# Two-layer mixture block: the weight splits of the 16-head attention cut into four pieces on GpSimd, and the expert round re-ordered

## The chip, the cores and the metric

The kernel runs on one core of one Trainium2 chip. The metric is the device time of one launch in microseconds, lower is better. The engines are TensorE (PE in the rows, its weight loads PEld), VectorE (DVE), ScalarE (ACT), GpSimd (POOL) and the DMA queues that SyncE (SP) and GpSimd issue. Each engine runs its own instructions in the order in which they are written, and the engines meet only at semaphores.

## The reference

`x` is 16 tiles of 128 rows of 128 numbers, `ctx` is 16 x 128 rows of 96. `ln` is a layer norm without weights. Four residual steps follow one another:

```
x = x + attention(ln(x), ctx)           # 1 head of 128, scores over the 128 rows of the same tile
x = x + experts0(ln(x))                 # softmax gate, top 2 of 8 experts, relu, hidden 256
x = x + attention16(ln(x), ctx)         # 16 heads of 64: q = x Wq, k = ctx Wk, v = ctx Wv, softmax, out Wo + bo
x = x + experts1(ln(x))                 # gate: selu(x wi + bi) wo + bo, 128 outputs, top 2 of these 128;
                                        # only picks below 8 name an expert; selu experts of hidden 512
```

In `experts1` a row takes part only where one of its two largest gate outputs has an index below 8, so few rows do.

## The kernel before

The 16 tiles stay in on-chip memory (`xs`) from the first load to the last store. The order of every engine's work is written out by hand, one block per engine; there is no planner. Waits are on semaphores. `chain.link(instruction)` makes an engine wait for its own instruction before it goes on, which is how one engine orders a write and a later read of the same buffer.

**Stage C, the chunks of the first expert layer.** Rows of 12 of the 16 tiles have been written to DRAM grouped by expert. A loop over `CH` = 31 chunks of 128 rows handles them, one chunk a turn. For chunk c: SP loads the rows (`xload`), PE transposes them (`transpose_chunk`, L780), VectorE copies the chunk's expert weights from `w1` into one of two buffers (`copy_w1`, L1723: 128 x 256 f32, both sides in on-chip memory) and the transposed rows out of the accumulator banks into one of two buffers (`copy_xT`, L1728), PE multiplies (`hidden_chunk`, 4 records: `ps<-xTc,w1c`), ScalarE applies relu, PE multiplies by the second weights (`output_chunk`, `ps<-w,hid`), ScalarE copies the result, and SP stores pairs of chunks to `yd`. PE's order in a turn is `transpose_chunk(c+2)`, `hidden_chunk(c+1)`, `output_chunk(c)`; after chunk 15 it also turns two tiles for the attention (`first_x`, L821). VectorE's order is `copy_w1(c+2)`, `copy_xT(c+2)`. `copy_w1(c)` waits until `hidden_chunk(c-2)` has used its buffer. `hidden_chunk(c)` waits for both copies of chunk c. Every eighth `copy_w1` (c = 0, 8, 16, 24) is preceded by eight register loads on VectorE. At c = 2, 6 and 18 VectorE also takes the moments of a tile (`moments`), GpSimd turns the variance into 1/sqrt (`power`, L497), and two turns later (c = 4, 8, 20) VectorE normalises (`scale`, L1568), waiting for it.

Beside this loop GpSimd prepares the 16-head attention. Its float32 products are made of two parts of reduced width, so each weight matrix is split: `split_weights(raw, hi, lo, done)` (L595 to L598) casts `raw` to `hi` (L597) and subtracts to get `lo` (L598). It is called for `wq1` (128 x 1024) before, and for `wk1` and `wv1` (96 x 1024 each) during the chunk loop, with the small `split_ctx(1)` (L606, L607, 96 x 256) between these two. After `wv1` GpSimd's next instruction is the `power` that serves c = 20.

**Stage D, the attention with 16 heads,** is a loop over the 16 tiles, written out, which begins on PE directly behind the last chunk (`first_q`).

**Stage E, the experts of the second layer.** Each row that takes part has a place among the 256 slots of a round (8 experts x 32 slots). `pick` (128 rows x 16 tiles x 256 slots, bf16, in four quarters) is the one-hot matrix of rows and slots; `make_pick(q)` (L1955, VectorE, 128 x 1024) writes a quarter. The number of rounds is read from the data; with these inputs it is one. The turn of the loop handles the slots of its round and then prepares the next round, whether or not there is one:

* PE: bias, `hidden`, `gather_weights` (it reads `pick`), `transpose_hidden`, `output(0)`, `output(1)`, `scatter(0)`, `scatter(1)` (96 multiplications that send the slots back to their rows, four banks `back_bank[q]`, each reported by `E_back` at the end of its quarter of `scatter(1)`), then `gather(q)` for the next round (12 multiplications each, from `pick`), then, after all four `E_x`, `transpose_pick(q)` (8 transposes each, L1172).
* VectorE: selu, slot weights (`wslot`), `split(0)`, `split(1)` (each result as three bf16 parts, L2022 to L2025, which `scatter` waits for), the new ranks (L2037, L2038), `make_pick(0..3)`, and the four additions of the banks into `xs` (L2044), each of which raises `E_x`.
* ScalarE: at the end of the turn `copy_pick(q)` (L1518) copies the transposed quarter from the accumulators. `transpose_pick(q)` for q = 2, 3 reuses the bank of q - 2 and waits for its copy. The banks of q = 1 and 3 are also `back_bank[2]`, so these wait for `E_x`.
* SP: stores each quarter of `xs` when its `E_x` is there.

Of the kernel before, what the change touches and what calls it, by code (L numbers as in the profile page):

```python
# [14 lines left out]
F32 = mybir.dt.float32  # L15
# [4 lines left out]
ALU = mybir.AluOpType  # L20
# [7 lines left out]
G = B // GT  # L28
N = GT * P
HEADS, DH = 16, 64  # L30
PAIRS = HEADS // 2
# [12 lines left out]
BIN = SLOTS // E8  # L44
# [11 lines left out]
def build(nc, x, ctxT, Wq0, bq0, Wk0, bk0, Wv0, bv0, Wg, W1, W2, Wq1, Wk1, Wv1, Wo1, bo1,  # L56
          gwi, gbi, gwo, gbo, ewi, ebi, ewo, ebo, out):
    with ExitStack() as stack:
# [5 lines left out]
        def sem(name):  # L64
            if name not in sems:
                sems[name] = stack.enter_context(nc.semaphore(name))
            return sems[name]
# [143 lines left out]
        rank, rankb = sb("rank", [P, B, E8]), sb("rankb", [P, B, E8], BF16)  # L211
# [104 lines left out]
        class Chain:  # L316
# [5 lines left out]
            def link(self, instruction, carried=False):  # L322

                self.n += 1
                instruction.then_inc(self.sem, 1)
                self.eng.wait_ge(self.sem, self.base + self.n)
                if carried and not isinstance(self.base, int):
                    carry_wait(self.eng)
# [128 lines left out]
        def _(pool):  # L457
# [90 lines left out]
            chain = Chain(pool, "pool")  # L548
# [45 lines left out]

            def split_weights(raw, hi, lo, done):  # L595

                chain.link(pool.tensor_copy(hi, raw))  # L597
                pool.tensor_tensor(lo, raw, hi.bitcast(F32), ALU.subtract).then_inc(sem(done), 1)  # L598

            def split_ctx(q):  # L600

# [61 lines left out]
        def _(pe):  # L663
# [462 lines left out]
            def gather(q, picked):  # L1126

                pe.wait_ge(sem("E_pick"), picked)
                if q == 0:
                    pe.wait_ge(sem("D_kept"), B)  # L1130
                for t in range(GT * q, GT * (q + 1)):
                    for k in range(3):
                        last = mm(xcb, xn3[:, k, t, :], pick[:, t, :], start=t == 0 and k == 0, stop=t == B - 1 and k == 2)
                if q == G - 1:
                    last.then_inc(sem("E_gx"), 1)
# [28 lines left out]
            def transpose_pick(c, q):  # L1164

                if not isinstance(c, int) or q >= 2:
                    pe.wait_ge(sem("E_pickT"), G * c + q - 1)
                bank = picked_bank[q % 2][:].rearrange("p t n -> p (t n)").bitcast(BF16)\
                    .rearrange("p (t h n) -> p t h n", t=GT, h=2)
                for t in range(GT):  # L1170
                    for h in range(2):
                        last = pe.transpose(bank[:, t, h, :], pick[:, GT * q + t, P * h:P * h + P], identb[:])  # L1172
                last.then_inc(sem("E_ptr"), 1)
# [22 lines left out]
            with pe.Fori(0, n_rounds) as c:  # L1196

                def hidden(h):
                    for j in range(HALF):
                        last = mm(hidden_bank[h][BIN * j:BIN * (j + 1), :, :], xc[:, P * h + BIN * j:P * h + BIN * (j + 1)],  # L1200
                                  ewis[:, HALF * h + j, :, :], start=False)
                    last.then_inc(sem("E_h"), 1)

                def transpose_hidden(h):
                    pe.wait_ge(sem("E_hid"), 2 * c + h + 1)
                    for f in range(F1):
                        last = pe.transpose(turned_bank[h][:, f, :], hh[h][:, P * f:P * (f + 1)], ident[:])
                    last.then_inc(sem("E_htr"), 1)

                def output(h):  # L1210
                    y = hidden_bank[h][:, 0, :]
                    mm(y, bin_of[:, h, :], ebos[:], stop=False)
                    pe.wait_ge(sem("E_hT"), 2 * c + h + 1)
                    for f in range(F1):
                        for j in range(HALF):
                            last = mm(y[BIN * j:BIN * (j + 1), :], hT[h][:, f, BIN * j:BIN * (j + 1)],
                                      ewos[:, HALF * h + j, f, :], start=False, stop=f == F1 - 1)
                    last.then_inc(sem("E_y"), 1)

                def scatter(h):  # L1220
                    pe.wait_ge(sem("E_y3"), 2 * c + h + 1)
                    for q in range(G):
                        bank = back_bank[q]
                        for t in range(GT):
                            for k in range(3):
                                last = mm(bank[:, t, :], pickT[:, GT * q + t, h, :], y3[:, k, h, :],
                                          start=h == 0 and t == 0 and k == 0, stop=h == 1 and t == GT - 1 and k == 2)
                        if h == 1:
                            last.then_inc(sem("E_back"), 1)

                hidden_bias(0)
                hidden_bias(1)
                pe.wait_ge(sem("E_xc"), c + 1)
                hidden(0)
                hidden(1)
                pe.wait_ge(sem("E_w3"), 1)
                gather_weights()
                pe.wait_ge(sem("D_glog"), G + 1)
                transpose_hidden(0)
                transpose_hidden(1)  # L1240
                output(0)
                output(1)
                pe.wait_ge(sem("E_pickT"), G * (c + 1))
                scatter(0)
                scatter(1)
                for q in range(G):
                    gather(q, G * (c + 1) + q + 1)
                pe.wait_ge(sem("E_x"), G * (c + 2))
                for q in range(G):
                    transpose_pick(c + 1, q)  # L1250


        @block.scalar
# [289 lines left out]
        def _(dve):  # L1543
# [407 lines left out]
            def make_pick(q):  # L1951

                out = pick[:, GT * q:GT * (q + 1), :].rearrange("p t (e s) -> p (t e) s", e=E8)
                slots = stretch(rankb[:, GT * q:GT * (q + 1), :].rearrange("p t e -> p (t e)").unsqueeze(2), 2, BIN)
                dve.tensor_tensor(out, stretch(iotab[:].unsqueeze(1), 1, GT * E8), slots, ALU.is_equal)\  # L1955
                    .then_inc(sem("E_pick"), 1)
# [50 lines left out]
            with dve.Fori(0, n_rounds) as c:  # L2007
                chain.loop(c, 2 + 2 + 2 * 3 + 2)
                dve.wait_ge(sem("E_gx"), c + 1)
                dve.tensor_copy(xc[:].rearrange("p (h n) -> p h n", h=2), ps[6][:, 0:2, :]).then_inc(sem("E_xc"), 1)  # L2010

                def selu(h):
                    dve.wait_ge(sem("E_e"), 2 * c + h + 1)
                    link(dve.tensor_scalar(ee[h], ee[h], SELU_ALPHA, -SELU_ALPHA, ALU.min, ALU.add))
                    dve.scalar_tensor_tensor(hh[h], hidden_bank[h][:].rearrange("p t n -> p (t n)"), 0.0, ee[h], ALU.max, ALU.add)\
                        .then_inc(sem("E_hid"), 1)

                def split(h):

                    y = hidden_bank[h][:, 0, :]  # L2020
                    dve.wait_ge(sem("E_y"), 2 * c + h + 1)
                    link(dve.tensor_scalar(y3[:, 0, h, :], y, wslot[:, h:h + 1], None, ALU.mult))  # L2022
                    link(dve.scalar_tensor_tensor(rest[:, h, :], y, wslot[:, h:h + 1], y3[:, 0, h, :], ALU.mult, ALU.subtract))
                    link(dve.tensor_copy(y3[:, 1, h, :], rest[:, h, :]))
                    dve.tensor_tensor(y3[:, 2, h, :], rest[:, h, :], y3[:, 1, h, :], ALU.subtract).then_inc(sem("E_y3"), 1)  # L2025

                selu(0)
                selu(1)
                dve.wait_ge(sem("E_gw"), c + 1)
                link(dve.tensor_tensor(wc3[:], ps[4][:, 0, 0:2 * 3 * E8].rearrange("p (h k e) -> p h k e", h=2, k=3),  # L2030
                                       stretch(in_bin[:].unsqueeze(2), 2, 3), ALU.mult))
                link(dve.tensor_reduce(wslot[:], wc3[:].rearrange("p h k e -> p h (k e)"), AX.X, ALU.add))
                split(0)
                split(1)

                dve.wait_ge(sem("E_ptr"), G * (c + 1))
                link(dve.tensor_scalar(rank[:], rank[:], -float(BIN), None, ALU.add))  # L2037
                link(dve.tensor_copy(rankb[:], rank[:]))  # L2038
                for q in range(G):
                    make_pick(q)  # L2040
                for q in range(G):
                    dve.wait_ge(sem("E_back"), G * c + q + 1)
                    xt = xs[:, GT * q:GT * (q + 1), :]
                    dve.tensor_tensor(xt, back_bank[q][:], xt, ALU.add).then_inc(sem("E_x"), 1)  # L2044
            chain.end(0)


# [35 lines left out]
```

## Time and profile before

| what | value |
| --- | --- |
| median of 3 runs | 414.21 us (414.21 to 414.25) |
| the profiled execution's own time | 416.24 us |
| its span | 414.5 us |
| busy PE, DVE, ACT, POOL | 371.4, 305.0, 252.1, 159.3 us |
| chunk loop on PE | 92.9 to 129.5 us |
| 16-head attention | 129.6 to about 350 us |
| turn of the expert loop | from 389.5 us to the end |

The shares of busy time say only that PE is the fullest engine. The chain of waits (each step back from the last instruction to whatever released it) says which engine's delay is a delay of the whole, and the timelines say what a single instruction took. A VectorE or GpSimd instruction whose duration is above that of its twins was held up inside, which no idle time shows.

### The profile page before, as it was taken

How to read it: one execution, taken by the hardware profiler on the slowest of the kernel's cores; microseconds unless marked ns; L12 is line 12 of the kernel's file. 1: busy time of each engine (PE TensorE's matmuls, PEld its weight loads, DVE VectorE, ACT ScalarE, POOL GpSimd, SP SyncE). 2: the span in 40 equal slices, each digit the busy share in tenths (PEclk: the TensorE clock that was granted, in tenths of full speed). 3: DMA queues.
4: the chain of work that ended last, by engine and by line, in shares of the span. 5: the costliest groups of instructions: out<-in, count | busy, mean ns of one | idle time of the engine just before them, and what ended most of it. 6: DMA issues, size and time to landing. Idle time of an engine off the chain costs nothing.

```text
span 414.5 us, 9760 instructions
## 1 busy us (share of the span) xinstructions
PE 371.4 (90%) x3299; PEld 312.4 (75%) x3299; DVE 305.0 (74%) x891; ACT 252.1 (61%) x764; POOL 159.3 (38%) x252
## 2 busy tenths in 40 slices
PE   2969897989899799999999999999999898997897
PEld 1656776958798688888888888888888675677586
DVE  3368945746852788888888888898887876779573
ACT  1655573244466786768776876778676775860413
POOL 3274475672811423543265334642333126211200
PEclk9968998899999999999999999999999999999999
DMA  5940210133342000000000073000000000000003
GB/s 173 305 165 2 71 47 32 40 114 99 102 111 73 21 8 25 13 14 13 14 22 16 7 287 152 16 12 4 1 2 2 0 2 2 2 0 2 0 4 101
DMA packets 20831, 21.48 MB, mean 52 GB/s; under 512 B 2952, under 2 KB 18416, under 8 KB 20272
## 3 DMA queue, kind: packets, MB, share of 16 engines
q1 hardware_dynamic: 19248, 17.73, 13.8%
q0 software_dynamic: 1536, 3.15, 2.6%
q8 instruction: 27, 0.44, 0.4%
q14 instruction: 20, 0.16, 0.1%
HBM read 15.17 MB, written 5.70 MB: 50 GB/s over the span
## 4 chain that ended last, share of the span: by engine, by line
PE 65%; ACT 13%; DVE 12%; issue 7%; DMA 2%; SPq 1%; POOL 1%; DVEq 0%; ACTq 0%
PE ps L665 54%; ACT pb L1425 9%; PE ps L932 6%; DVE qk L1871 1%; DVE qk L1955 1%; SPq L356 1%; ACT xng L1308 1%; DMA bv0r<-in_bv 1%; PE ps L726 1%; DVE xs L1623 1%; DVE xs L1751 1%; DMA xload<-xd 1%; PE ps L780 1%; ACT pb L1277 1%; DVE xng L1568 1%
## 5 line engine op out<-in xcount | busy, mean ns | idle before, releaser
L1425 ACT ACTIVATE pb<-ps,nmax 128x128 f32<-128x128 f32 x256 | 78.5, 395 | 1.8 <-DVE nmax L1839 1.8
L497 POOL TENSOR_TENSOR rstd<-var,neghalf 128x4 f32<-128x4 f32 x25 | 25.9, 1037 | 133.4 <-DVE var L1562 133.4
L1839 DVE TENSOR_REDUCE nmax<-ps 128x4 f32<-128x512 f32 x64 | 41.3, 686 | 10.1 <-PE ps L665 10.1
L1862 DVE TENSOR_TENSOR pb<-pb,psums 128x512 f32<-128x512 f32 x64 | 44.7, 698 | 2.2
L1417 ACT COPY pb<-ps 128x512 f32<-128x512 f32 x48 | 26.6, 589 | 29.4 <-PE ps L932 29.4
L665 PE MATMUL ps<-w,hid 128*128 128x128 f32 (+1 forms) x252 | 36.7, 287 | 0.6 <-issue 0.5
L665 PE MATMUL ps<-pb,v 128*64 128x128 f32 x512 | 35.0, 279 | 1.5 <-DVE pb L1846 1.4
L932 PE MATMUL ps<-ident,pb 128*128 128x128 f32 x256 | 35.2, 280 | 0.5 <-DVE pb L1862 0.5
L529 POOL DMA_INDIRECT shifted<-yd,topiD x24 | 27.0, 1124 | 20.1 <-DMA yd<-hid 14.3
L665 PEld LDWEIGHTS ps<-w,hid 128*128 128x128 f32 x252 | 33.1, 201 | 1.6 <-issue 1.2
L665 PEld LDWEIGHTS ps<-pb,v 128*64 128x64 f32 x512 | 27.4, 136 | 7.2 <-issue 3.5
L1425 ACT ACTIVATION_READ_ACCUMULATOR pb<-ps,nmax 128x1 f32 x128 | 32.1, 251 | 0.0
L665 PE MATMUL ps<-wo,headsT 128*128 128x128 f32 x256 | 31.3, 275 | 0.7 <-issue 0.7
L932 PEld LDWEIGHTS ps<-ident,pb 128*128 128x128 f32 x256 | 27.4, 141 | 5.3 <-DVE pb L1862 1.5
L665 PEld LDWEIGHTS ps<-wo,headsT 128*128 128x128 f32 x256 | 29.8, 192 | 0.9 <-issue 0.9
L1851 DVE TENSOR_REDUCE psums<-pb 128x4 f32<-128x512 f32 x32 | 21.9, 686 | 7.1 <-ACT pb L1425 6.6
L518 POOL DMA_INDIRECT xd<-xng,topiD x24 | 23.4, 975 | 8.8 <-issue 6.7
L1518 ACT COPY pb<-ps 128x1024 bf16<-128x1024 bf16 x8 | 7.6, 1023 | 28.0 <-PE ps L1172 28.0
L665 PE MATMUL ps<-qk 64*128 64x128 f32 x256 | 18.6, 284 | 4.6 <-ACT pb L1425 4.1
L1557 DVE BATCH_NORM_STATS2 stats<-xs 128x6 f32<-128x128 f32 x64 | 15.2, 283 | 9.3 <-DMA ctx_all<-in_ctxT 5.0
L665 PEld LDWEIGHTS ps<-qk 64*128 64x128 f32 x256 | 15.8, 187 | 7.7 <-issue 6.7
L665 PE MATMUL ps<-xTc,w1c 128*128 128x128 f32 x124 | 19.4, 279 | 2.3 <-DVE xTc L1728 2.3
(297 smaller groups left out, 951.4 us busy)
## 6 DMA issues: line engine op xcount, KB each, us to landing
w<-in_W SPq DMA_DIRECT2D x2, 1024.0 KB, 9.0
ewis<-in_ewi SPq DMA_DIRECT2D x1, 2048.0 KB
ewos<-in_ewo SPq DMA_DIRECT2D x1, 2048.0 KB
xload<-xd SPq DMA_DIRECT2D x31, 64.0 KB, 2.0
yd<-hid SPq DMA_DIRECT2D x15, 128.0 KB, 1.8
xs<-in_x SPq DMA_DIRECT2D x4, 256.0 KB, 6.2
out_x<-xs SPq DMA_DIRECT2D x4, 256.0 KB, 2.9
ctx_all<-in_ctxT SPq DMA_DIRECT2D x4, 192.0 KB, 7.8
```

The source lines that it names most:

```text
L497: pool.tensor_tensor(rstd[:], var[:], neghalf[:], ALU.pow).then_inc(sem("ln_rstd"), 1)
L518: pool.indirect_dma_start(xrows, bass.IndirectOffsetOnAxis(ap=slots[:, GT * g + t, k:k + 1], axis=0), xnB(g)[:, t, :], None).then_inc(sem( ...
L529: pool.indirect_dma_start(gathered[b % 2][:, k, :], None, yd.rearrange("c p d -> (c p) d"), bass.IndirectOffsetOnAxis(ap=yslots[:, b, k:k ...
L665: return pe.matmul(dst, lhsT, rhs, start=start, stop=stop)
L932: last = pe.transpose(ps[4 + a][:, h, :], prob[2 * u + a][:, h, :], ident[:])
L1417: act.copy(probT[2 * u + a][:], ps[4 + a][:]).then_inc(sem(f"C_pT{u}{a}"), 1)
L1425: last = act.activation(prob[2 * u + a][:, h, :], ps[2 + a][:, h, :], ACT.Exp, bias=nmax[2 * u + a][:, h:h + 1], accum_out=psums[2 * u + a ...
L1518: act.copy(pickT[:, GT * q:GT * (q + 1), :, :], bank).then_inc(sem("E_pickT"), 1)
L1557: last = dve.bn_stats(stats[:, t, :], src)
L1839: dve.tensor_reduce(nmax[2 * u + a][:], ps[2 + a][:], AX.X, ALU.max, negate=True)\
L1851: link(dve.tensor_reduce(psums[2 * u][:], prob[2 * u][:], AX.X, ALU.add))
L1862: dve.tensor_tensor(prob[k][:], prob[k][:], stretch(psums[k][:].unsqueeze(2), 2, P), ALU.mult)\
```

## The change

`split_weights` makes four pieces of 256 columns, each a cast, a wait for it, and a subtraction, in place of one cast and one subtraction of 1024 columns; the last subtraction raises the semaphore. This holds for `wq1`, `wk1` and `wv1`.

In the expert turn VectorE now makes the new ranks and `make_pick(0)` before `split(0)`, `make_pick(1)` and `make_pick(2)` after `split(1)`, then the four additions, then `make_pick(3)`. PE, after `scatter(1)`, does `gather(0)`, `transpose_pick(0)`, `gather(1)`, `gather(2)`, waits for all four `E_x`, and then does `transpose_pick(1)`, `transpose_pick(2)`, `gather(3)`, `transpose_pick(3)`.

```diff
             def split_weights(raw, hi, lo, done):
 
-                chain.link(pool.tensor_copy(hi, raw))
-                pool.tensor_tensor(lo, raw, hi.bitcast(F32), ALU.subtract).then_inc(sem(done), 1)
+                for i in range(0, PAIRS, 2):
+                    some = slice(i, i + 2)
+                    chain.link(pool.tensor_copy(hi[:, some, :], raw[:, some, :]))
+                    last = pool.tensor_tensor(lo[:, some, :], raw[:, some, :], hi[:, some, :].bitcast(F32), ALU.subtract)
+                last.then_inc(sem(done), 1)
...
                 scatter(0)
                 scatter(1)
-                for q in range(G):
-                    gather(q, G * (c + 1) + q + 1)
+                gather(0, G * (c + 1) + 1)
+                transpose_pick(c + 1, 0)
+                gather(1, G * (c + 1) + 2)
+                gather(2, G * (c + 1) + 3)
                 pe.wait_ge(sem("E_x"), G * (c + 2))
-                for q in range(G):
-                    transpose_pick(c + 1, q)
+                transpose_pick(c + 1, 1)
+                transpose_pick(c + 1, 2)
+                gather(3, G * (c + 1) + 4)
+                transpose_pick(c + 1, 3)
...
-                split(0)
-                split(1)
-
                 dve.wait_ge(sem("E_ptr"), G * (c + 1))
                 link(dve.tensor_scalar(rank[:], rank[:], -float(BIN), None, ALU.add))
                 link(dve.tensor_copy(rankb[:], rank[:]))
-                for q in range(G):
-                    make_pick(q)
-                for q in range(G):
+                make_pick(0)
+                split(0)
+                split(1)
+
+                def add_back(q):
                     dve.wait_ge(sem("E_back"), G * c + q + 1)
                     xt = xs[:, GT * q:GT * (q + 1), :]
                     dve.tensor_tensor(xt, back_bank[q][:], xt, ALU.add).then_inc(sem("E_x"), 1)
 
+                make_pick(1)
+                make_pick(2)
+                add_back(0)
+                add_back(1)
+                add_back(2)
+                add_back(3)
+                make_pick(3)
```

## Rows read from the trace of the kernel before

**Rows 1.** The profile's page: span, and the chain that ended last by engine.

```profile
span 414.5 us, 9760 instructions
...
PE 65%; ACT 13%; DVE 12%; issue 7%; DMA 2%; SPq 1%; POOL 1%; DVEq 0%; ACTq 0%
```

**Rows 2.** The chain of waits, 84 to 146 us: start us, us, what.

```profile
107.44 0.88 issue
...
114.45 0.22 PE ps L821 x2
```

**Rows 3.** Timeline of VectorE: start us, us, engine, line, operation, [idle before].

```profile
106.38 2.02 DVE L1723 COPY w1c<-w 128x256 f32 x1 [0.21 <-PE ps L665]
...
109.51 1.08 DVE L1723 COPY w1c<-w 128x256 f32 x1 [0.51 <-PE ps L665]
...
110.72 2.31 DVE L1723 COPY w1c<-w 128x256 f32 x1
...
119.08 0.34 DVE L1568 TENSOR_SCALAR xn<-xs,mv,rstd 128x128 f32<-128x128 f32 x1
...
121.31 0.29 DVE L1723 COPY w1c<-w 128x256 f32 x1 [1.14 <-PE ps L665]
```

**Rows 4.** Timeline of GpSimd, the splits and the next power.

```profile
104.78 1.03 POOL L597 CAST wkh<-wk 96x1024 fp32r<-96x1024 f32 x1
105.90 2.35 POOL L598 TENSOR_TENSOR wkl<-wk,wkh 96x1024 fp32r<-96x1024 f32 x1
108.19 0.46 POOL L606 CAST ctxh<-ctxg 96x256 fp32r<-96x256 f32 x1
...
110.51 2.37 POOL L598 TENSOR_TENSOR wvl<-wv,wvh 96x1024 fp32r<-96x1024 f32 x1
117.91 1.05 POOL L497 TENSOR_TENSOR rstd<-var,neghalf 128x4 f32<-128x4 f32 x1 [5.02 <-DVE var L1562]
...
158.02 0.39 POOL L606 CAST ctxh<-ctxg 96x256 fp32r<-96x256 f32 x1
158.49 0.72 POOL L607 TENSOR_TENSOR ctxl<-ctxg,ctxh 96x256 fp32r<-96x256 f32 x1
```

**Rows 5.** Timeline of PE: the first multiplications of chunks 12, 17, 22, 23, 24.

```profile
106.62 0.61 PE L665 MATMUL ps<-xTc,w1c 128*128 128x128 f32 x4
...
114.61 0.61 PE L665 MATMUL ps<-xTc,w1c 128*128 128x128 f32 x4
...
119.67 0.61 PE L665 MATMUL ps<-xTc,w1c 128*128 128x128 f32 x4
...
120.67 0.61 PE L665 MATMUL ps<-xTc,w1c 128*128 128x128 f32 x4
...
121.86 0.71 PE L665 MATMUL ps<-xTc,w1c 128*128 128x128 f32 x4
```

**Rows 6.** Timeline of all engines, 392 us to the end.

```profile
397.77 0.35 DVE L2022 TENSOR_SCALAR y<-ps,wslot 128x128 bf16<-128x128 f32 x1 [1.93 <-PE ps L665]
...
399.24 5.52 PE L665 MATMUL ps<-y,pb 128*128 128x128 bf16 x96 [0.19 <-DVE y L2025]
...
400.37 0.22 DVE L2037 TENSOR_SCALAR rank<-rank 128x128 f32<-128x128 f32 x1
...
400.88 4.63 DVE L1955 TENSOR_TENSOR qk<-iotab,rankb 128x1024 bf16<-128x1024 bf16 x4
...
404.60 5.40 PE L665 MATMUL ps<-qk,w 128*128 128x256 bf16 x48
405.43 2.48 DVE L2044 TENSOR_TENSOR xs<-ps,xs 128x512 f32<-128x512 f32 x4
406.14 2.31 SPq L452 DMA_DIRECT2D out_x<-xs  x4
...
409.84 1.06 PE L1172 MATMUL ps<-identb,qk 128*128 128x128 bf16 x16
410.49 3.76 ACT L1518 COPY pb<-ps 128x1024 bf16<-128x1024 bf16 x4 [13.65 <-PE ps L1172]
```

## The prediction

> **What bounds the kernel now.** I read the page first, then the chain of waits in the two stretches that the change touches, then the timelines of single engines there. The page gives a span of 414.5 us and a chain that is PE for 65% and "issue" for 7% [rows 1]. PE is the engine to serve, so a stall counts only where PE stands in it. Two places matter.
>
> *Chunk loop.* In steady state a turn takes 1.00 us: the first multiplications of chunks 22 and 23 start at 119.67 and 120.67 [rows 5]. From chunk 12 (106.62) to chunk 17 (114.61) are five turns in 7.99 us. Five turns at 1.00 and the two tiles that PE turns for the attention (0.22 us, [rows 2]) are 5.22, so PE loses 7.99 - 5.22 = 2.77 us. The chain shows where: 0.88 us of "issue" at 107.44 [rows 2], one of two such pieces (the other is 1.20 us at 111.75), each followed by a VectorE copy. The VectorE timeline tells the cause. The weight copy L1723 takes 0.29 us undisturbed (121.31), but 2.02 us at 106.38, 1.08 at 109.51 and 2.31 at 110.72 [rows 3]. These end at 108.40, 110.59 and 113.03. GpSimd's long instructions end at 105.90 + 2.35 = 108.25, at about 110.43 (the cast of `wv1`, which starts 1.11 us ahead of 110.51), and at 110.51 + 2.37 = 112.88 [rows 4]. Each held copy ends 0.15 us behind a GpSimd instruction. So such a copy waits until the GpSimd instruction that is running has ended, and it gets in at that boundary although GpSimd goes on at once.
>
> *Expert turn.* At the end of the kernel PE does four `gather`s from 404.60, 5.24 us to the first transpose at 409.84 (1.31 us each), then 16 transposes; ScalarE copies four quarters from 410.49 to 414.25 [rows 6]. That is the end of the program. Nothing is computed from these copies, but the program is over only when they are. The third and fourth transposes wait for the first two copies, so the end is a row of four ScalarE copies behind the last `gather`.
>
> **Part 1, four pieces in each split.** *What a piece costs.* The same two instructions on 256 columns exist: the cast at 158.02, the subtraction at 158.49 [rows 4], so 0.47 us from start to start; the subtraction lasts 0.72, and GpSimd's next one starts about 0.05 us ahead of its end (108.25 against 108.19), so 0.67. A piece is 0.47 + 0.67 = 1.14, a split 4.56. Now a split is 1.12 + 2.29 = 3.41 [rows 4]. Each split grows by 1.15 us of GpSimd time. The split of `wq1` lies mostly ahead of the loop, and nothing on GpSimd is due behind it for microseconds; it now runs about 1.2 us into the first turns, at most 0.1 us on PE by the sum below.
>
> *What a held copy costs now.* The longest instruction is 0.72 us, so a copy is held at most 0.72 + 0.15 - 0.29 = 0.58 us, where it was 1.73 and 2.02. How much can a turn swallow? The copy for chunk c is released when `hidden_chunk(c-2)` is done, 0.76 us after that one's start (106.38 against a start of 105.62, one turn before 106.62). It needs 0.29, the copy of the rows 0.20 more behind it, and 0.05 to PE: 0.54 of the 1.24 us that are left till PE's turn. So 0.70 us are absorbed, and single pieces of 0.58 cost PE nothing. *The exception* is chunk 16, whose copy is preceded by eight register loads. At chunk 24 the same loads leave VectorE idle for 1.14 us ahead of the copy at 121.31, and PE's turn is 121.86 - 120.67 = 1.19, 0.19 late [rows 3, 5]. In the kernel before, these loads passed in the shadow of the long stall. Now chunk 16 pays 0.19 plus what a piece holds it (0 to 0.58). Pieces laid from 104.78 at 1.14 put its copy (due near 110.26) in a subtraction with about 0.25 us left. I take 0.45 us, bounds 0.2 and 0.8. Part 1 so frees 2.77 - 0.45 = 2.3 us on PE.
>
> *What is late next on GpSimd.* Its work from 104.78 is 4.56 + 1.21 + 4.56 = 10.33, ending at 115.1, and the copies that get in between push it. How much, one row shows: the cast of 256 columns at 108.19, behind such a copy, took 0.46 against 0.39 at 158.02 [rows 4], 0.07. Ten copies are 0.7, so GpSimd is free at 115.8. Its next `power` takes 1.05 and VectorE starts 0.12 later: 117.0. VectorE wants it at 119.08 - 2.3 = 116.8 [rows 3]. This covers almost exactly; the 0.2 us are within the 0.70 that a turn swallows. No loss, but no spare either.
>
> The Trainium skill ("SBUF — State Buffer", "Who interferes with whom") says that the ports which VectorE and GpSimd share are held for a whole instruction by whoever issues first, and that the other is fully blocked; this speaks against the change too, since GpSimd is then blocked by each whole copy. By it ten copies of 0.29 push GpSimd by 2.9 us instead of 0.7, `power` ends 2.2 us later, and after the 0.70 that are swallowed about 1.7 us are lost again. The 0.07 of the row is far less than 0.29, so I go by the row; the same loss stands below as a rival worked from rows.
>
> *Behind the loop.* `first_q` waits for the chunks and for two small copies, then scores and softmax follow without a DMA in the chain, so a shift is passed on whole. The row loads (`xload`) keep their distance in turns; the steady turns show that it suffices. One wait of 0.55 us for such a load falls at 101.3, ahead of the stretch; one more of that size is a bound of Part 1.
>
> **Part 2, the expert turn.** *VectorE.* Ranks and the first quarter of `pick` move ahead of `split(0)`, which starts at 397.77 after 1.93 us idle [rows 6], from 395.84. Ranks take 400.88 - 400.37 = 0.51 and a quarter (4.63 / 4) 1.16 to 1.23, together 1.74, so they end at 397.6, 0.15 us ahead of need. `split(0)` stays; if it didn't fit, everything behind would slip by the excess, at most 0.5 (bound). `split(1)` now ends at about 400.4; two quarters until 402.7. `scatter` runs from 399.24 to about 404.7; its second half reports banks at about 402.7, 403.3, 404.0, 404.7. The additions take 0.60 each (2.48 / 4) and end near 405.5, then the last quarter at 406.7.
>
> *PE.* `gather(0)` still starts at 404.60. Eight transposes take 0.48. Then: transposes 0 at 405.93, `gather(1)` 406.4, `gather(2)` 407.7, transposes 1 at 409.0 (`E_x` complete at 405.5), transposes 2 at 409.5 (the first copy done at 407.7), `gather(3)` 410.0 (its quarter done at 406.7), transposes 3 at 411.3. ScalarE starts 0.65 to 0.75 after a transpose group and takes 1.01: 412.05 to 413.06, while copy 1 (409.75) and copy 2 (410.7) are done before. The end moves from 414.25 to 413.06: 1.2 us saved, bounds 0.7 (`split(0)` pushed by 0.5) and 1.4 (a tighter pass from transpose to copy). All the work is still there; what goes is three ScalarE copies from behind PE's last step. The stores leave 2.6 us earlier than 406.14 and set nothing.
>
> **Sum.** 2.3 + 1.2 = 3.5 us. The span goes from 414.5 to 411.0. The profiled execution's own time is 416.24, 1.74 above its span and 2.0 above the median; I take the saving off the median: 414.21 - 3.5 = 410.7 us.
>
> **Rivals.** *A. GpSimd late.* Each piece waits longer for VectorE, or VectorE for it, and VectorE stands at its wait for `power` at c = 20. For it: the cover is nil, and thirteen copies meet pieces. Against: 0.07 per meeting. Part 1 falls to 0.5 to 1.3 us; at 0.6, 414.21 - 1.8 = 412.4. *B. Part 1 gives nothing*, because another wait (row loads) fills the gap: 414.21 - 1.2 = 413.0. Against: turns at 1.00 us with the same loads. *C. Slower: the copy doesn't get in between pieces.* The three held copies got in where one instruction followed another after 1 us or more; if GpSimd's shorter instructions follow one another with the ports kept, a copy waits for the rest of the whole split. From 105.4 to 109.3 that is 3.9 us, and near 4.3 in the second; less 0.7 each, 6.8 us against 2.77: 4.0 lost, 1.2 gained, 417.0. It decides once PE loses over 2.77 + 1.2 = 3.97 us in this stretch. Against it are the boundaries at 108.25, 110.43 and 112.88. *D. Only Part 1 lands*, the last copies being bound otherwise: 414.21 - 2.3 = 411.9.
>
> **How the numbers follow.** Forecast 0.66; A 0.14; D 0.08; B 0.07; C 0.05. The forecast's own bounds are 2.77 - 0.2 + 1.4 = 4.0 and 2.77 - 0.8 - 0.55 + 0.7 = 2.1 us saved, 410.2 to 412.1. With a little beyond the lower end and A and D inside, the range is 409.9 to 412.7; B and C stay out. A measurement of this kernel tells 0.2% (0.83 us) from no change. Faster by more: forecast, A, D and B, together 0.95, less what may come out smaller: 0.93. Within: 0.03. Slower: 0.04.
>
> **What would show it.** Right: in the changed profile no L1723 copy above 0.9 us; chunk 12 to chunk 17 on PE in 5.4 to 5.9 us; the `power` for c = 20 right behind the last subtraction; the attention starting 2.3 us earlier against the loop's start; `split(0)` waiting for PE, not for VectorE; the last L1518 copy about 1.2 us sooner counted from the end of `scatter`. Wrong: copies of 2 us and more (C), VectorE idle before L1568 (A), PE waiting for `xload` (B), or the end at something other than L1518 (D).

## The result and the profile after

| comparison | kernel before, median (range, runs) | changed kernel, median (range, runs) | ratio, 95% interval |
| --- | --- | --- | --- |
| the measured result | 414.55 (413.69 to 416.72, 16) | 413.27 (410.98 to 415.42, 16) | 0.9959 [0.9939, 0.9978] |
| repeated | 415.91 (414.14 to 419.32, 29) | 413.12 (411.97 to 415.08, 12) | 0.9930 [0.9904, 0.9956] |
| repeated | 415.71 (414.54 to 418.34, 17) | 412.94 (411.59 to 417.24, 12) | 0.9941 [0.9909, 0.9972] |

The change is faster, by 1.3 us in the first comparison of medians and by 2.8 in the two others; by the ratios of the table it is 1.7, 2.9 and 2.5 us. The forecast was 3.5 us less and 410.7 us (409.9 to 412.7). The measured 413.27 lies outside. The three runs known before the change spread over 0.04 us; larger samples spread over 3 to 6 us, of both kernels.

The profiled execution of the changed kernel took 415.42 us, the slowest of its 16 runs, with a span of 413.7 against 414.5 of before. Its line numbers are 2 to 7 above the old ones. The stretches, in us (a row each in the timelines of PE and ScalarE):

| stretch | before | changed | difference |
| --- | --- | --- | --- |
| to the first multiplication of chunk 0 | 93.57 | 92.71 | -0.86 |
| from there to the attention's (`ps<-xT,wqh`, first row at 130.06 and 127.45) | 36.49 | 34.74 | -1.75 |
| from there to the first `scatter` multiplication | 269.18 | 272.38 | +3.20 |
| from there to the end of the last copy L1518 / L1525 | 15.01 | 13.60 | -1.41 |

So both places gained (1.75 and 1.41, 3.16 together), and 3.20 us were lost in a stretch that the change does not touch.

*The held copies are gone.* VectorE's timeline of the changed kernel, its longest copies:

```profile
104.36 0.73 DVE L1730 COPY w1c<-w 128x256 f32 x1 [0.26 <-PE ps L668]
...
107.37 0.50 DVE L1730 COPY w1c<-w 128x256 f32 x1 [0.26 <-PE ps L668]
...
110.37 0.65 DVE L1730 COPY w1c<-w 128x256 f32 x1 [0.26 <-PE ps L668]
...
116.52 0.35 DVE L1575 TENSOR_SCALAR xn<-xs,mv,rstd 128x128 f32<-128x128 f32 x1
```

They answer to 1.08 to 2.31 us in [rows 3]. The last row is the `scale` of chunk 20 and has no idle time before it: VectorE did not wait for `power`. GpSimd's timeline shows why:

```profile
104.89 0.46 POOL L599 CAST wkh<-wk 96x256 fp32r<-96x256 f32 x1
105.42 0.81 POOL L600 TENSOR_TENSOR wkl<-wk,wkh 96x256 fp32r<-96x256 f32 x1
106.18 0.39 POOL L599 CAST wkh<-wk 96x256 fp32r<-96x256 f32 x1
106.66 0.72 POOL L600 TENSOR_TENSOR wkl<-wk,wkh 96x256 fp32r<-96x256 f32 x1
...
113.66 0.74 POOL L600 TENSOR_TENSOR wvl<-wv,wvh 96x256 fp32r<-96x256 f32 x1
115.44 1.05 POOL L497 TENSOR_TENSOR rstd<-var,neghalf 128x4 f32<-128x4 f32 x1 [1.04 <-DVE var L1569]
```

GpSimd was done at 114.40 and stood idle for 1.04 us until `power`, which waited for VectorE's `var`. A copy that got in between cost it 0.07 (0.46 against 0.39). Most of this 1.04 us is owed to the stall of PE that comes next: in the repeat without that stall it is 0.30 us.

*PE in the chunk loop*, chunks 12, 16, 17 and 18:

```profile
105.61 0.61 PE L668 MATMUL ps<-xTc,w1c 128*128 128x128 f32 x4
...
109.62 0.61 PE L668 MATMUL ps<-xTc,w1c 128*128 128x128 f32 x4
...
111.39 0.33 PE L783 MATMUL ps<-ident,xload 128*128 128x128 f32 x1 [0.50 <-DMA xload<-xd]
111.56 0.62 PE L668 MATMUL ps<-xTc,w1c 128*128 128x128 f32 x4
112.40 0.71 PE L668 MATMUL ps<-w,hid 128*128 x4 [0.22 <-issue]
...
113.05 0.61 PE L668 MATMUL ps<-xTc,w1c 128*128 128x128 f32 x4
```

Four turns of 1.00 us follow one another, where [rows 5] had 2.77 us of loss. But then PE waits for a row load, and behind it for its own register loads. The chain of waits names the load:

```profile
108.07 3.28 DMA xload<-xd
```

It took 3.28 us where the median landing is 2.0. From chunk 16 to 18 PE takes 3.43 us, where 2.22 would be free of waits (two turns of 1.00 and the two tiles): 1.21 us given back.

The load is the second of the pair for chunks 18 and 19, and `transpose_chunk(18)` waits for both. In the kernel before, SyncE sends this pair at 108.57, so the second load leaves about 0.5 us later, and PE takes chunk 18 at 114.50:

```profile
108.57 0.85 SPq L421 DMA_DIRECT2D xload<-xd  x2
...
114.50 0.27 PE L780 MATMUL ps<-ident,xload 128*128 128x128 f32 x1
```

That left it 5.4 us to land, with two held copies in between. In the changed kernel PE is ready for it at 110.73, 2.7 us behind 108.07.

*The attention.* The granted clock by stretches (start:end us, length, busy of each engine with counts, PEclk, DMA share, GB/s); 1.00 is 2.4 GHz, 0.50 is 1.2 GHz:

```profile
133.60:135.60 2.00, 0.45 (x4) 0.24 (x3) 1.32 (x4) 2.00 (x12) 0.00 (x0) 1.00 0.13 33
135.60:137.60 2.00, 1.72 (x16) 1.59 (x16) 1.18 (x3) 1.11 (x4) 0.00 (x0) 0.64 0.03 8
137.60:139.60 2.00, 2.00 (x11) 1.94 (x10) 1.76 (x5) 0.59 (x1) 0.00 (x0) 0.51 0.00 0
...
322.00:324.00 2.00, 1.44 (x24) 1.23 (x24) 1.90 (x5) 1.83 (x9) 0.00 (x0) 0.97 0.00 0
324.00:326.00 2.00, 2.00 (x16) 1.78 (x15) 1.14 (x3) 0.00 (x0) 0.00 (x0) 0.50 0.00 0
```

Two stretches ran at the lower clock, each behind one in which PE was busy for little (0.45 of 2.0 us; near 320, 0.88 of 2.0). In the profiled execution of before the clock was 1.00 all through the attention. Each cost 1.6 to 1.7 us, by the chain of waits: from the attention's start to the first long group of 44 multiplications it was 23.8 us, 22.2 before, and from that group to the last tile's `project_out` 188.3, 186.7 before. Together they are the 3.20 us, within 0.1.

*The expert turn:*

```profile
397.17 1.23 DVE L1962 TENSOR_TENSOR qk<-iotab,rankb 128x1024 bf16<-128x1024 bf16 x1
...
398.36 0.35 DVE L2029 TENSOR_SCALAR y<-ps,wslot 128x128 bf16<-128x128 f32 x1
...
399.83 5.52 PE L668 MATMUL ps<-y,pb 128*128 128x128 bf16 x96
...
403.38 2.70 DVE L2050 TENSOR_TENSOR xs<-ps,xs 128x512 f32<-128x512 f32 x4
...
411.77 0.61 PE L1175 MATMUL ps<-identb,qk 128*128 128x128 bf16 x8
412.42 1.01 ACT L1525 COPY pb<-ps 128x1024 bf16<-128x1024 bf16 x1 [0.28 <-PE ps L1175]
```

Against [rows 6], one ScalarE copy stands behind PE's last group of transposes, and the end is 13.60 us behind the start of `scatter`. The first quarter of `pick` ends just as `split(0)` starts, so nothing is left of the 0.15 us to spare; still `scatter` starts no later, 5.88 us behind the first selu instruction on VectorE (393.95) where it was 5.96 (393.28).

### The profile page after: what moved, and what is told of

It reads as the page before. It is cut to its first block, busy times and chain, and to the rows that moved or that the text cites. A ratio compares the mean times of both kernels' runs of the same rounds, so it can differ in the third digit from the quotient of the medians.

```text
span 413.7 us, 9778 instructions
## 1 busy us (share of the span) xinstructions
PE 371.6 (90%) x3299; PEld 312.7 (76%) x3299; DVE 302.3 (73%) x891; ACT 253.0 (61%) x764; POOL 162.0 (39%) x270
## 4 chain that ended last, share of the span: by engine, by line
PE 65%; DVE 13%; ACT 12%; issue 6%; DMA 2%; POOL 1%; SPq 0%; DVEq 0%; ACTq 0%; POOLq 0%
PE ps L668 55%; ACT pb L1432 9%; PE ps L935 7%; DVE xng L1575 1%; DVE stats L1564 1%; DVE qk L1878 1%; DVE xs L1630 1%; DVE qk L1962 1%; PE ps L783 1%; ACT xng L1315 1%; DMA xload<-xd 1%; PE ps L1175 1%; DVE xs L1758 1%; DMA xs<-in_x 1%; POOL rstd L497 1%
## 5 line engine op out<-in xcount | busy, mean ns | idle before, releaser
L935 PE MATMUL ps<-ident,pb 128*128 128x128 f32 x256 | 37.0, 289 | 0.5 <-DVE pb L1869 0.5
L935 PEld LDWEIGHTS ps<-ident,pb 128*128 128x128 f32 x256 | 28.9, 146 | 5.5 <-DVE pb L1869 1.5
L1525 ACT COPY pb<-ps 128x1024 bf16<-128x1024 bf16 x8 | 7.8, 1016 | 26.3 <-PE ps L1175 26.3
L668 PE MATMUL ps<-kT,qT 64*128 64x128 f32 x256 | 19.2, 290 | 3.0 <-ACT pb L1432 3.0
```

Of the source, the lines that this page charges most:

```text
L668: return pe.matmul(dst, lhsT, rhs, start=start, stop=stop)
L935: last = pe.transpose(ps[4 + a][:, h, :], prob[2 * u + a][:, h, :], ident[:])
L1525: act.copy(pickT[:, GT * q:GT * (q + 1), :, :], bank).then_inc(sem("E_pickT"), 1)
```

## The experiments

Each trace gives the loop (first multiplication of chunk 0 to the attention's), the attention with the gate (to the first `scatter`), and the turn (to the last copy). Each time is set against the kernel before in the same comparison; the ratio is the one that was measured with it and can differ from the ratio of the two medians by up to 0.003.

**1 and 2. Each part alone.** The kernel before with the pieces only, and with the re-ordered expert turn only; the diffs are the two parts of the change.

> The kernel before with the splits in four pieces and the old expert turn. Theory 1 (both parts work, the rest of the forecast went to row loads, register loads and the clock): the held weight copies of 1 to 2.3 us are gone (none above 0.9), chunk 12 to chunk 18 on PE takes 7.4 us with a row load waited for and 6.8 without (9.04 before), time 1.2 to 2.0 us under before. Rival (all of the measured gain is the expert turn's): within 0.5 us of before.

> The splits as before, the expert turn re-ordered. Theory 1: from the first scatter multiplication to the end of the last L1518-type copy 13.6 us, 15.0 before; time 1.2 to 1.4 us under before. Rival (the turn's gain is lost elsewhere, the gain is the pieces'): under 0.4 us.

| kernel | median us (range, runs) | ratio to before | loop | attention | turn |
| --- | --- | --- | --- | --- | --- |
| pieces only | 414.56 (413.65 to 417.17, 12) | 0.9966 [0.9941, 0.9990] | 35.58 | 270.95 | 15.00 |
| turn only | 414.34 (412.44 to 416.27, 12) | 0.9952 [0.9926, 0.9978] | 37.02 | 269.96 | 13.60 |

Before had 415.91 in both. The turn alone gives its 1.4 us in the trace to the hundredth, and 1.6 in the medians (2.0 by the ratio). The pieces alone give 1.35 in the medians. Both rivals (all the gain is the other's) fall. Chunks 12 to 18 take 7.57 us with the pieces alone, near the 7.4 expected with a late load. With the pieces the longest copy in this stretch is 0.75 us:

```profile
106.00 0.75 DVE L1726 COPY w1c<-w 128x256 f32 x1 [0.26 <-PE ps L668]
```

The late row load is here too, at the same chunk, and takes back 1.34 us (3.56 for two turns, 2.22 free). PE's timeline and the chain:

```profile
113.17 0.33 PE L783 MATMUL ps<-ident,xload 128*128 128x128 f32 x1 [0.63 <-DMA xload<-xd]
```

```profile
109.72 3.40 DMA xload<-xd
...
113.95 0.22 issue
```

With the old splits (turn only) PE does not wait there; its loop has the held copies (2.30, 1.96 and 1.08 us).

**3. The changed kernel again,** unchanged, twice.

> The changed kernel again, for its spread and for another trace. Theory 1: again 1 to 3 us under before, and the runs spread over 3 to 4 us, since stretches at the lower clock fall in other places; in this trace they lie elsewhere than at 136 and 323 us. Rival (the change itself brings the clock down at 136 us, by leaving PE too idle ahead of it): the lower clock lies at 136 us again.

> The changed kernel a third time, beside the one with sooner loads on the same chip. Theory 1 (3.0 to 3.8 us freed in the two places, 1.2 us of it lost where a row load is late): 2 to 3 us under before. Rival (the first comparison's 1.3 to 1.7 us is the true gain, the rest being the spread): 1 to 2 us.

Times are in the table at the top. Traces: loops 34.38 and 34.74, attention 272.34 and 269.48, turns 13.60 both. The gain of the two further comparisons is 2.8 us in the medians (2.9 and 2.5 by ratio), as Theory 1 had it. At chunks 16 to 18 the first loses nothing, the second 1.08. So three of the four traces with pieces and the old loads lose 1.1 to 1.3 us there. The lower clock lies at 133 to 137 and at 321 to 325 us again in the first repeat:

```profile
133.00:137.00 4.00, 3.16 (x23) 2.96 (x24) 2.98 (x8) 1.94 (x7) 0.00 (x0) 0.65 0.02 4
...
321.00:325.00 4.00, 3.60 (x26) 3.41 (x27) 3.12 (x8) 1.33 (x5) 0.00 (x0) 0.61 0.00 0
```

My expectation that it would lie elsewhere fell; experiment 5 takes this up.

**4. Row loads one pair sooner.** SP waits for a pair's result before it goes on to the next load. The buffers are free earlier than that.

```diff
-            for i in range(NX - 1):
+            for i in range(NX):
                 load_chunks(i)
             for i in range(pairs):
-                if i + NX - 1 < pairs:
-                    load_chunks(i + NX - 1)
+                if i + NX < pairs:
+                    load_chunks(i + NX)
                 store_chunks(i)
```

> The changed kernel with SP issuing each pair of row loads one pair sooner (four pairs ahead of the first store in place of three). If late row loads took part of the gain: no PE wait for a row load in the chunk loop (0.50 and 0.35 us of idle before), the loop 0.6 to 1.3 us shorter, time 0.6 to 1.3 us under the changed kernel's. Rival (the late load is an accident of one execution): no difference, under 0.3 us.

> The changed kernel with sooner row loads again. Theory 1: 3.5 to 5 us under before and 1 to 2 us under the changed kernel, its runs within 2 us of one another, no PE wait for a row load in the trace, loop from first multiplication to the attention's 33.4 us. Rival (its first result was a lucky few runs): as the changed kernel.

| kernel | median us (range, runs) | ratio to before | loop | attention | turn |
| --- | --- | --- | --- | --- | --- |
| changed, sooner loads | 411.11 (410.26 to 411.74, 6) | 0.9876 [0.9835, 0.9918] | 33.35 | 269.83 | 13.59 |
| the same again | 412.63 (410.66 to 413.26, 6) | 0.9909 [0.9879, 0.9939] | 33.57 | 269.28 | 13.60 |

No PE wait for a row load is left in either trace, although single loads still took 3.3 and 3.4 us to land. The second load for chunks 18 and 19 now leaves 4.7 us ahead of its use in the first trace. Chunks 12 to 18 take 6.31 us in the first (9.04 before, 7.44 changed). PE's timeline there, chunks 16, 17, 18:

```profile
108.26 0.61 PE L668 MATMUL ps<-xTc,w1c 128*128 128x128 f32 x4
...
109.48 0.61 PE L668 MATMUL ps<-xTc,w1c 128*128 128x128 f32 x4
...
110.56 0.61 PE L668 MATMUL ps<-xTc,w1c 128*128 128x128 f32 x4
```

The register loads of PE, 0.49 us behind a late row load, now cost 0.08. Against the changed kernel in the same comparison the ratio is lower by 0.0054 and 0.0032, 2.2 and 1.3 us (2.0 and 0.3 in the medians); the traces say 1.2 (34.62, mean of the changed kernel's three, against 33.46). Of this 1.2 us about 0.8 is at chunks 12 to 18 and 0.4 at chunks 6 to 8, where the kernel before also waits for a row load. This version has the lowest medians of its comparisons. The intervals overlap in both pairs, so how much it gains is known to about 1 us only, and the second result (3.1 us under before, 0.3 under the changed kernel, runs over 2.6 us) is below what I expected in medians.

The GpSimd work has no spare time left here. VectorE waits for `power` in the first trace:

```profile
114.27 0.35 DVE L1575 TENSOR_SCALAR xn<-xs,mv,rstd 128x128 f32<-128x128 f32 x1 [0.20 <-POOL rstd L497]
```

The turn of PE in which this falls takes 1.11 us; in the second trace, with GpSimd idle for 0.29 us ahead of `power`, the same turn takes 1.06. So rival A's mechanism sets in once the row loads are in time, but costs little so far.

**5. Is the low clock the change's doing?** The kernel before once more, and PE kept busy where it stood idle.

> The kernel before once more, for a second trace. If the lower clock in the attention is an accident of where an execution falls, it appears in this trace too in about half the cases (at 135 to 140 us or 320 to 330 us; each stretch costs 0.8 to 1.7 us between the attention's first multiplication and the first scatter, which took 269.2 us without one). If the change brings it, no stretch at the lower clock lies behind 100 us here.

Ratio 0.9993 [0.9967, 1.0019]; loop 36.99, attention 269.63, turn 15.00. The lower clock shows in the kernel before as well, behind a stretch with PE busy for 1.18 of 3.0 us:

```profile
137.00:140.00 3.00, 1.18 (x18) 1.00 (x16) 2.33 (x5) 2.85 (x12) 0.00 (x0) 1.00 0.12 27
140.00:143.50 3.50, 3.50 (x24) 3.17 (x22) 1.91 (x6) 2.33 (x8) 1.12 (x2) 0.58 0.00 0
```

The second part adds, in the changed kernel with sooner loads, 28 small multiplications in the first tile and 16 in each of the last two, into a bank that nobody reads (their results are not used):

```diff
+            def keep_busy(n):
+                for i in range(n):
+                    mm(ps[4][:, 0, :], identb[:], identb[:])
...
                     attend(b - 1, 1 - s, 1)
+                if b == 0:
+                    keep_busy(28)
+                if b >= B - 2:
+                    keep_busy(16)
                 scores(b, s, 1)
```

> The changed kernel with the row loads sooner and, in the attention, small bf16 multiplications into an unused bank where PE stands idle: 28 in the first tile, 16 in each of the last two (ahead of the second scores). If the low clock at 135 and 323 us comes from these idle stretches, none of it is left behind 100 us, attention to scatter takes 269.2 us (269.8 to 272.4 in traces with it), and the time is 0.5 to 2.5 us under the version with sooner loads alone (0.9876 of before). Rival (idle PE isn't what the clock follows, or the extra work delays the scores): same or slower than that version.

Median 411.55 (410.73 to 413.18, 5 runs), ratio 0.9901 [0.9868, 0.9933]: no gain over 0.9876 and 0.9909. In the trace:

```profile
130.50:135.00 4.50, 4.25 (x58) 3.94 (x57) 3.51 (x8) 3.52 (x14) 0.65 (x2) 1.00 0.08 18
...
125.00:395.00 270.00, 254.91 (x2478) 213.71 (x2477) 219.72 (x546) 184.82 (x594) 96.46 (x164) 1.00 0.08 26
```

The clock is 1.00 throughout, as forecast, but the attention takes 269.95 us, 0.7 more than without fillers and at full clock (269.28). One sooner-loads trace had full clock without fillers too, so this single trace does not show that they prevent the drop. The five runs show no time gained.

**6. Sooner loads in the kernel before.**

> The kernel before with the sooner row loads only. If late loads cost both kernels, 0.6 to 1.3 us under before. If they cost the changed kernel alone (the held copies gave the loads time to land), under 0.5 us: only the wait at 101 us goes.

Median 415.54 (413.61 to 417.69, 11 runs), before 416.31 (21 runs), ratio 1.0002 [0.9976, 1.0028]. The trace has a loop of 35.77, 1.06 less than the mean of the three with old splits and old loads (36.83), and the held copies are as before:

```profile
103.11 1.98 DVE L1723 COPY w1c<-w 128x256 f32 x1 [0.26 <-PE ps L665]
...
107.41 2.32 DVE L1723 COPY w1c<-w 128x256 f32 x1
```

Of the gain in the loop 0.9 us is at chunks 6 to 8, the wait ahead of the held copies. The time does not tell 1 us from none, so the loads alone stay undecided. This trace also has the lower clock at about 393 to 397 us, in the expert turn ahead of `scatter`, which cost about 1.3 us of its 270.47 from the attention's start to `scatter`. Against this trace the pieces are worth 35.77 - 33.48 (mean of the three traces with both) = 2.29 us.

## Why the prediction was wrong

*Held copies: right.* None above 0.82 us in any trace with pieces; a copy gets in at the boundaries between pieces, so rival C fell. The price of a piece, 1.14, and of a meeting, 0.07, held: GpSimd needed 10.65 us from 103.75 to 114.40, where 10.33 undisturbed and 0.7 were forecast. The sign for `power` (right behind the last subtraction) did not come: it started 1.04 us later, when its input was there. Rival A fell in the changed kernel, though by little where PE did not stall: 0.30 us to spare in one repeat, and VectorE waiting 0.20 us with sooner loads. A push of 2.9 us, as I had worked out from the Trainium skill ("SBUF — State Buffer", "Who interferes with whom") by charging each whole copy, was 0.3 here.

*Register loads on VectorE, 0.45 us: mis-sized, 0 measured.* Chunk 16 comes 1.00 us behind chunk 15. Why they cost nothing here and 0.19 us at chunk 24 was not tried.

*"The row loads keep their distance in turns; the steady turns show that it suffices": the step that failed in the mechanism.* I took the median landing of steady turns for a bound, and had a late load only as a bound of 0.55. The load behind chunk 18 has 2.7 us to land where it had 5.4; the slowest landing of each trace is 3.0 to 3.8 us. The 2.77 us of held copies had been time in which that load could land. The wait costs 0.6 to 0.85 us by itself, and 0.49 more comes to light at PE's own register loads at chunk 16; that they had been hidden by work already in PE's queue is my reading, not tried by itself. Together 1.1 to 1.3 us in three of four traces, and none with sooner loads. Part 1 measured 1.60 us over chunks 12 to 18 in the profile, forecast 2.3; with the loads sooner, 2.73.

*"A shift is passed on whole" failed in the profiled execution.* The attention took 3.20 us more there, all of it at the lower clock; the sum had no term for the clock. I had read the single trace of before, with full clock there, as the rule. Over all traces the stretch took 269.2 to 272.4 us: two at full clock without fillers (269.18 before, 269.28 with sooner loads), the two of 272.3 to 272.4 in the changed kernel, both with a drop near 321 to 325 us. Whether the change makes the drops likelier is open. Four traces with the old splits had none at 321 to 325 us, and of six with pieces and no fillers two had one; between 132 and 144 us two of the four and five of the six had one. The mean of the stretch is 269.8 us over the four and 270.7 over the six, so 0.9 us of the gain may be lost there, but with a spread of up to 3 us so few traces do not show it.

*Expert turn: 1.2 forecast, 1.41 measured* in every trace with the new order, with `split(0)` not delayed. I allowed 0.75 us from the transposes to the copy, and it was 0.65. Rival D fell. Of rival B the mechanism was right (another wait, for a row load, fills part of the gap) and its price too high; that the measured 413.27 lies so near its 413.0 is chance, as Part 1 alone gives 1.35 us.

*The base.* I took 3.5 us off 414.21, a median of three equal runs. Larger samples of the same kernel have 414.55 to 416.31. The work freed, 1.75 + 1.41 = 3.2 us in the profile, is near the forecast, in part by luck: the late load took 1.21 us off it, and 0.45 us of register loads that I had charged, 0.2 us more in the turn and less waiting for a row load at 101 us made up for some of that. The medians give 1.3, 2.8 and 2.8. That the first is so much less is not explained by anything that these runs show but their spread. Part of the spread lies ahead of the change: the chunk loop begins between 90.99 and 94.21 us, early where less of the expert layer before it ran at the lower clock. Mean granted clock from 40 to 90 us, the changed kernel's first repeat (loop from 91.04) and then before (from 93.57):

```profile
40.00:90.00 50.00, 44.65 (x308) 36.85 (x306) 32.44 (x166) 24.30 (x60) 31.96 (x44) 0.97 0.20 60
```

```profile
40.00:90.00 50.00, 45.10 (x312) 38.48 (x311) 33.66 (x173) 23.72 (x59) 29.79 (x40) 0.93 0.19 58
```

## What to carry to other kernels

Before a stall is taken away, look at what became ready in its shadow: each transfer and each run of register loads behind it needs its slack counted again, against the slowest landing in the trace and not the median. Here the stall that went, 2.77 us, came off the load's time to land one for one (5.4 to 2.7). A long GpSimd instruction beside short VectorE copies between on-chip buffers is worth cutting into pieces shorter than the slack of a turn. And a range for a change of 1% needs the spread of more executions than three, and the clock row of more than one trace.

## What was unexpected of the hardware

* One PE wait of 0.50 us for a transfer made 1.21 us of loss: the eight register loads behind it came into the open (0.22 us of "issue", a turn of 1.49 for 1.00), while at the same chunk they cost 0.08 or less where PE had not waited. At chunk 24 PE's own cost 0.55 us in every trace, whether VectorE's register loads had held PE up two turns before (1.19 us) or not (1.04 and 1.01); what decides this was not tried.
* At the lower clock 16 score multiplications took 1.85 us for 1.16 and, in the chain of waits, 8 transposes 1.92 for 1.02. The clock fell behind stretches with PE busy for 0.45 of 2.0, 0.88 of 2.0 and 1.18 of 3.0 us, in some executions and not in others at the same place of the same program.
* A 1.0 us GpSimd instruction with 4 elements a lane (`power`, 97.86 to 98.94 in the trace of before) did not hold a VectorE copy: the copy at 98.44 took its usual 0.29 us, while those beside 1024-column instructions waited for the end. In all eleven traces each copy that started during such a `power` of the chunk loop took 0.28 to 0.30 us.
